# Residual sums kept in PSUM accumulators, and two norms of one layer under one root, in a four-layer gated transformer kernel

## What was changed

Each accumulation that ends in the residual sum now has the residual placed into its accumulators by matmuls with the identity, ahead of the products: four matmuls of 128x256 after the two with zeros, and in layer 2's FFN four more with the identity times the gate for the inner residual. The gate goes into the routing weights (layers 1 to 3), into layer 0's product of gate and up, and into the linear attention's mixed values. The norm behind these accumulations (after the FFNs of layers 0 and 2, and after layer 2's linear attention) reads its statistics from PSUM, the first half while the second is still summed; the sums are copied to x by ScalarE. After the self-attention the squares of the RMS norm are taken by ScalarE from PSUM. Layer and RMS norm ahead of the self-attention share their statistics and one call for both roots. The zero matmuls of an FFN move ahead of the router, and the placement stands between the norm's transposes and the wait for its output. The result is stored in two halves. The diff, cut:

```diff
+def place_in_sums(nc, c, bank, ident, src, first=True):
+
+    if first:
+        for half in range(2):
+            nc.tensor.matmul(c.ps[:, bank + half, :], c.zero_bf[:, 0:P], c.zero_bf[:], start=True, stop=True,
+                             skip_group_check=True)
+    for t in range(TT):
+        nc.tensor.matmul(c.ps[:, bank + t // 2, (t % 2) * D:(t % 2 + 1) * D], ident, src[:, t, :],
+                         start=False, stop=True, skip_group_check=True)
...
+        self.roots = TT if second is None else 2 * TT
...
         if self.rms:
-            for t in range(TT):
-                settle(dve, own, V.tensor_tensor_reduce(
-                    out=self.square[:], in0=src[:, t, :], in1=src[:, t, :], scale=1.0, scalar=0.0,
-                    op0=ALU.mult, op1=ALU.add, accum_out=self.moments[:, t, 1:2]))
+            c = self.c
+
+            def copy_sums(half):
+                V.tensor_copy(flat(src[:])[:, half * 2 * D:(half + 1) * 2 * D], c.ps[:, c.sum_bank + half, :])                    .then_inc(c.x_added.sem, 1)
+            dve.wait_ge(c.sum_seen.sem, c.sum_seen.at(1))
+            copy_sums(0)
...
+            c, marks = self.c, []
+
+            def statistics(t):
+                if self.live and t % 2 == 0:
+                    c.sum_ready(dve, t // 2)
+                done = V.bn_stats(self.stats[:, t, :], c.sum_of(t) if self.live else src[:, t, :])
+                if self.live and t % 2 == 1:
+                    done.then_inc(c.sum_seen.sem, 1)
+                    marks.append((c.sum_seen.sem, c.sum_seen.at(t // 2 + 1)))
+                else:
+                    marks.append((own.sem, own.up(done)))
+
+            def aggregate(t):
+                dve.wait_ge(*marks[t])
+                return own.up(V.bn_aggr(self.moments[:, t, :], self.stats[:, t, :]))
+            statistics(0)
+            for t in range(1, TT):
+                statistics(t)
+                aggregate(t - 1)
+            dve.wait_ge(own.sem, aggregate(TT - 1))
+            if self.second is not None:
+                own.up(V.tensor_scalar(self.var[:, TT:2 * TT], self.moments[:, :, 1], 1.0 + self.second,
+                                       self.eps * self.second, ALU.mult, ALU.add))
+                dve.wait_ge(own.sem, own.n)
+            V.tensor_scalar(self.var[:, 0:TT], self.moments[:, :, 1], self.eps, None, ALU.add)\
+                .then_inc(self.var_ready.sem, 1)
+            if self.live:
+                c.x_ready(dve)
...
+        if self.second is not None:
+            for t in range(TT):
+                V.tensor_scalar(self.first_out[:, t, :], src[:, t, :], self.moments[:, t, 0:1], self.rstd[:, t:t + 1],
+                                ALU.subtract, ALU.mult).then_inc(self.first_done.sem, 1)
...
+    def squares(self, act):
+
+        for t in range(TT):
+            if t % 2 == 0:
+                self.c.sum_ready(act, t // 2)
+            self.nc.scalar.activation(self.dst[:, t, :], self.c.sum_of(t), ACT.Square,
+                                      accum_out=self.moments[:, t, 1:2])                .then_inc(self.c.sum_seen.sem if t % 2 else self.squared.sem, 1)
...
-        settle(dve, own, V.memset(weight[:, :, E:E + 1], 1.0))
+        settle(dve, own, V.tensor_copy(weight[:, :, E:E + 1], self.gate.unsqueeze(2).broadcast_to([P, TT, 1])))
...
-        settle(dve, own, V.tensor_tensor(weight[:, :, 0:E], prob[:], inv[:].unsqueeze(2).broadcast_to([P, TT, E]),
-                                         ALU.mult))
+        settle(dve, own, V.scalar_tensor_tensor(out=weight[:, :, 0:E], in0=prob[:], scalar=self.gate,
+                                                in1=inv[:].unsqueeze(2).broadcast_to([P, TT, E]), op0=ALU.mult,
+                                                op1=ALU.mult))
...
-            norm.tensor(pe, wait=context is None)
+            norm.tensor(pe, wait=False)
             if context is not None:
                 context.values(pe)
-                norm.ready(pe)
+            if beside is not None:
+                pe.wait_ge(beside.kept.sem, beside.kept.at(3))
+            place_in_sums(nc, c, 4, c.ident[:], c.x)
+            if residual is not None:
+                pe.wait_ge(gated_ready.sem, gated_ready.at(1))
+                place_in_sums(nc, c, 4, gated_ident[:], residual, first=False)
+            norm.ready(pe)
             if not fp4:
                 norm.features_kept(pe)
                 router.score(pe)
-            if beside is not None:
-                pe.wait_ge(beside.kept.sem, beside.kept.at(3))
-            for bank in (4, 5):
-                nc.tensor.matmul(ps[:, bank, :], c.zero_bf[:, 0:P], c.zero_bf[:], start=True, stop=True,
-                                 skip_group_check=True)
...
+                    if final and t % 2:
+                        last.then_inc(summed.sem, 1)
+                if not final:
+                    last.then_inc(downed.sem, 1)
...
+            if residual is not None:
+                norm.squares(act)
...
+                nc.scalar.activation(gated_ident[:], c.ident[:], ACT.Identity, scale=c.gate[:, gate:gate + 1])\
+                    .then_inc(gated_ready.sem, 1)
...
+            for half in range(2 if seen_first else 1):
+                act.wait_ge(summed.sem, summed.at(half + 1))
+                if seen_first:
+                    act.wait_ge(seen.sem, seen.at(half + 1))
+                nc.scalar.copy(flat(c.x[:])[:, half * 2 * D:(half + 1) * 2 * D], ps[:, 4 + half, :]).then_inc(added.sem, 1)
...
-                product = hidden if fp4 else acted_buf
-                V.tensor_tensor(product[:, p, :], acted_buf[:, p, :], ps[:, 2 * p + 1, :], ALU.mult)\
-                    .then_inc(multiplied.sem, 1)
+                if fp4:
+                    V.scalar_tensor_tensor(out=hidden[:, p, :], in0=acted_buf[:, p, :], scalar=factor[:],
+                                           in1=ps[:, 2 * p + 1, :], op0=ALU.mult, op1=ALU.mult)\
+                        .then_inc(multiplied.sem, 1)
...
-            if residual is not None:
-                settle(dve, own, V.scalar_tensor_tensor(out=flat(c.x[:]), in0=flat(residual[:]), scalar=factor[:],
-                                                        in1=flat(c.x[:]), op0=ALU.mult, op1=ALU.add))
-            dve.wait_ge(downed.sem, downed.at(J))
-            for t in range(TT):
-                V.scalar_tensor_tensor(out=c.x[:, t, :], in0=ps[:, 4 + t // 2, (t % 2) * D:(t % 2 + 1) * D],
-                                       scalar=factor[:], in1=c.x[:, t, :], op0=ALU.mult, op1=ALU.add)\
-                    .then_inc(added.sem, 1)
-            dve.wait_ge(added.sem, added.at(TT))
-        c.x_updated(added)
+            if not seen_first:
+                dve.wait_ge(summed.sem, summed.at(2))
+                V.tensor_copy(flat(c.x[:])[:, 2 * D:4 * D], ps[:, 5, :]).then_inc((added_too if last else added).sem, 1)
...
+            pe.wait_ge(with_bias.sem, with_bias.at(1))
+            place_in_sums(nc, c, 6, c.ident[:], biased)
...
+            nc.scalar.activation(mixedT[:, 0, :], ps[:, 4, :], ACT.Identity, scale=c.gate[:, 2:3])\
+                .then_inc(back_act.sem, 1)
+            for half in range(2):
+                act.wait_ge(seen.sem, seen.at(half + 1))
+                nc.scalar.copy(flat(c.x[:])[:, half * 2 * D:(half + 1) * 2 * D], ps[:, 6 + half, :]).then_inc(added.sem, 1)
...
+            bo = c.rows[:, ROW["bo"]:ROW["bo"] + D].unsqueeze(1).broadcast_to([P, TT, D])
+            V.scalar_tensor_tensor(out=biased[:], in0=bo, scalar=c.gate[:, 2:3], in1=c.x[:], op0=ALU.mult, op1=ALU.add)\
+                .then_inc(with_bias.sem, 1)
...
-            bo = c.rows[:, ROW["bo"]:ROW["bo"] + D]
-            for t in range(TT):
-                dve.wait_ge(projected.sem, projected.at(2 * (t // 2) + 2))
-                settle(dve, own, V.tensor_tensor(biased[:, t, :], ps[:, 6 + t // 2, (t % 2) * D:(t % 2 + 1) * D], bo,
-                                                 ALU.add))
-                V.scalar_tensor_tensor(out=c.x[:, t, :], in0=biased[:, t, :], scalar=c.gate[:, 2:3],
-                                       in1=c.x[:, t, :], op0=ALU.mult, op1=ALU.add).then_inc(added.sem, 1)
...
-            for norm in norms:
-                norm.tensor(pe)
-            for i in range(2):
-                nc.tensor.matmul(ps[:, ACC + i, :], c.zero_bf[:, 0:P], c.zero_bf[:], start=True, stop=True,
-                                 skip_group_check=True)
+            norm.tensor(pe)
...
+            pe.wait_ge(norm.first_done.sem, norm.first_done.at(TT))
+            place_in_sums(nc, c, ACC, c.ident[:], z)
...
-            norms[0].gpsimd(pool)
-            norms[1].gpsimd(pool, root_only=True)
-            pool.wait_ge(norms[1].normed.sem, norms[1].normed.at(TT))
+            norm.gpsimd(pool)
+            pool.wait_ge(norm.normed.sem, norm.normed.at(TT))
             rest(0, 0, 0, QKV, qkv_top, qkv_cut)
-            norms[1].gpsimd_cut(pool)
...
```

(85 more changed lines are left out.)

60 lines of the change are left out of this document (32 added, 28 removed).

## The computation

```python
def _layernorm(x, eps=1e-05):
    m = jnp.mean(x, axis=-1, keepdims=True); v = jnp.var(x, axis=-1, keepdims=True)
    return (x - m) / jnp.sqrt(v + eps)
def rmsnorm(x, w):                       # eps 1e-6
    return x * rsqrt(mean(square(x)) + EPS) * w
# layer i:
x = x + g_xattn[i] * xattn_i(_layernorm(x), ctx)
x = x + g_ffn[i] * ffn_i(_layernorm(x))
# ffn of layer 2, z its input, which is _layernorm(x):
z2 = z + self_attention(rmsnorm(z, ln1_w))
out = z2 + moe(rmsnorm(z2, ln2_w))
```

## The kernel as it stood

| | |
|---|---|
| time, median of 3 runs | 917.53 us (917.47 to 918.4) |
| the profiled execution's own time | 919.44 us |
| its span in the profile | 917.7 us |
| TensorE (PE) busy | 779.9 us (85%) |
| VectorE (DVE) busy | 549.2 us (60%) |
| ScalarE (ACT) busy | 298.1 us (32%) |
| GpSimd (POOL) busy | 248.4 us (27%) |
| chain that ended last, by engine | PE 39%, DVE 8%, issue 6% |

### Profiler output for the unedited kernel

One profiled execution on the slowest core, in us unless ns is written; L12 is line 12 of the kernel. 1 busy time (PEld: TensorE's weight loads), 2 busy tenths in 40 slices (PEclk: granted clock), 3 DMA queues, 4 the chain that ended last, 5 costly groups with the idle time before them and its releaser, 6 DMA issues.

```text
span 917.7 us, 13314 instructions
## 1 busy us (share of the span) xinstructions
PE 779.9 (85%) x4610; PEld 587.7 (64%) x4610; DVE 549.2 (60%) x1231; ACT 298.1 (32%) x511; POOL 248.4 (27%) x149
## 2 busy tenths in 40 slices
PE   5999797899789999569999995899996689638996
PEld 3667686454578866358888884688884233326885
DVE  4577875677565562435655656565555688465554
ACT  1234221555433202133434422333320366412331
POOL 2505331300235316032222311245540100023440
PEclk9999999899979999879999998899997799956999
DMA  9601267000322001251111001222220000002210
GB/s 323 170 1 51 49 83 91 1 3 2 100 78 86 23 1 38 61 194 46 48 46 46 11 0 45 78 86 86 86 68 19 0 2 2 1 23 70 86 51 23
DMA packets 23116, 52.25 MB, mean 57 GB/s; under 512 B 3235, under 2 KB 7715, under 8 KB 23075
## 3 DMA queue, kind: packets, MB, share of 16 engines
q1 hardware_dynamic: 23075, 51.71, 20.6%
HBM read 49.01 MB, written 2.49 MB: 56 GB/s over the span
## 4 chain that ended last, share of the span: by engine, by line
PE 39%; DVE 8%; issue 6%; DMA 1%; POOL 1%; ACT 1%; SPq 1%; DVEq 0%; POOLq 0%; ACTq 0%
PE ps L893 13%; PE ps L902 6%; PE ps L1841 2%; PE ps L1804 2%; PE ps L1830 2%; PE ps L1757 2%; PE ps L1759 2%; PE ps L1758 2%; DMA l3x_q_stack<-l3x_m_turned 1%; PE ps L352 1%; PE ps L880 1%; DVE l2a_mix_top L1997 1%; DVE l2a_mix_rest L1999 1%; PE ps L1816 1%; SPq L1204 1%
## 5 line engine op out<-in xcount | busy, mean ns | idle before, releaser
L978 POOL TENSOR_TENSOR l2f_w_rest<-slots,l2f_w_top 128x768 fp32r<-128x768 f32 x25 | 52.6, 2107 | 62.3 <-ACT l2f_w_top L934 50.2
L1878 POOL TENSOR_TENSOR l2a_w_rest<-l2a_w,l2a_w_top 128x1536 fp32r<-128x1536 f32 (+1 forms) x16 | 37.9, 2376 | 113.4 <-ACT l2a_w_top L1906 111.5
L352 PE MATMUL ps<-ident,h 128*128 128x128 f32 x80 | 17.0, 382 | 48.0 <-DVE h L314 32.3
L1371 DVE TENSOR_REDUCE l3x_top<-ps 128x1 f32<-128x512 f32 x64 | 43.3, 690 | 15.3 <-PE ps L1235 15.1
L1371 DVE TENSOR_REDUCE l1x_top<-ps 128x1 f32<-128x384 f32 x64 | 39.1, 623 | 17.0 <-PE ps L1239 16.8
L352 PEld LDWEIGHTS ps<-ident,h 128*128 128x128 f32 x80 | 13.8, 204 | 49.9 <-DVE h L314 24.5
L978 POOL TENSOR_TENSOR l0f_w_rest<-slots,l0f_w_top 128x768 fp32r<-128x768 f32 x16 | 32.2, 2024 | 47.7 <-ACT l0f_w_top L934 47.7
L893 PE MATMUL ps<-h_top,l2f_w_top 128*128 128x512 f32 x100 | 44.5, 445 | 0.0
L978 POOL TENSOR_TENSOR l3f_w_rest<-slots,l3f_w_top 128x768 fp32r<-128x768 f32 x16 | 32.9, 2062 | 40.2 <-ACT l3f_w_top L934 38.7
L1991 DVE COPY l_kT<-ps 128x384 f32<-128x384 f32 x32 | 16.4, 553 | 42.4 <-PE ps L1816 42.4
L1024 DVE TENSOR_TENSOR l2f_acted<-l2f_acted,ps 128x512 f32<-128x512 f32 x25 | 17.2, 687 | 40.4 <-PE ps L893 40.4
(11 more groups left out here) (490 smaller groups left out, 2391.4 us busy)
## 6 DMA issues: line engine op xcount, KB each, us to landing
slots<-in_moe_w SPq DMA_DIRECT2D x55, 384.0 KB, 3.1
l2a_w<-in_l2a_w SPq DMA_DIRECT2D x8, 768.0 KB, 4.4
k_stack<-in_fp_w SPq DMA_DIRECT2D x8, 384.0 KB, 11.9
k_stack<-l0x_k_bounce SPq DMA_DIRECT2D x12, 256.0 KB
l2a_w<-in_l2a_w SPq DMA_DIRECT2D x8, 256.0 KB, 3.2
z<-in_fp_s SPq DMA_DIRECT2D x4, 384.0 KB
k_stack<-in_fp_s SPq DMA_DIRECT2D x4, 384.0 KB
l0x_k_bounce<-l0x_k_parts SPq DMA_DIRECT2D x3, 512.0 KB, 5.2
```

What stands on the lines that cost most here:

```text
L352: last = self.nc.tensor.transpose(self.c.ps[:, k, t * P:(t + 1) * P], piece, self.c.ident[:])
L978: nc.gpsimd.tensor_tensor(w_rest[:, slot, :], slots[:, slot, :], w_top[:, slot, :], ALU.subtract)\
L1371: V.tensor_reduce(top[:, 2 * b + half, h:h + 1], ps[:, bank, 0:width], AX.X, ALU.max)\
L1878: nc.gpsimd.tensor_tensor(w_rest[:, slot, lo:hi], w[:, slot, lo:hi], w_top[:, slot, lo:hi], ALU.subtract).then_inc(cut.sem, 2)
```

## Measured

Run time went down by 1.5%.

The changed kernel took 903.36 us in the median of 4 runs (901.45 to 905.89), the kernel before 917.96 us beside it (917.47 to 920.62). The ratio is 0.9845, with a 95% interval of 0.9818 to 0.9873: 14.6 us faster by the medians. The profiled execution took 905.89 us with a span of 903.8 us, the slowest of the four, so the trace shows 13.9 us. TensorE is busy for 786.9 us instead of 779.9, VectorE for 541.4 instead of 549.2.

A forecast was written before the change was run, and what follows sets the result against it. Between stages one chain from last matmul through update, statistics and norm to transposes sets the time while TensorE idles. 4.8 + 2.0 + 4.3 + 1.8 - 1.3 + 1.7 + 3.5 = 16.8, less 0.8: 16 us saved, 901.5 us, range 895 to 909.

The forecast's parts named there:

- Handovers into attention 1 and 3: Into attention of layers 1 and 3: update leaves the path, half the statistics run under the last matmuls; about 2.4 us each.
- The end: At the kernel's end: the residual sum is complete in PSUM and half the statistics run early; 1 us saved.
- The entry of layer 2: At the entry of layer 2: update off the path, half the statistics under the last matmuls; 1 us saved.
- Start of self-attention: Second norm leaves the path, weights' cast and first remainder come last; TensorE starts near 394.3 instead of 398.65, 4.3 us earlier.
- End of self-attention: Behind self-attention: the adds (1.42 us) go and the squares move to ScalarE; 1.8 us saved.
- Price of placement: Placement matmuls: 0.34 us each, 1.3 us a stage, 2.7 with eight, mostly in idle time; 1.3 us paid in self-attention.
- The 0.8 us for the gate: Layer 0's FFN: the gate, now multiplied in the hidden product, costs 0.8 us.
- The clock: TensorE's clock stays up: 1.7 us gained at linear attention's output projection, 3.5 over three routers and first tiles behind them.

## Review

### Why the prediction was right, and which of its steps missed

The main cause of the 14.6 us is that the handovers between stages became shorter: the residual update left the chain, and the statistics moved forward. The last product used to be followed by the gated update in SBUF (1.66 us) and by all statistics (1.40 us); now the sum is complete in PSUM, half the statistics run beside the last products, and the copy to x runs on ScalarE beside VectorE's other half. In the two traces the handovers into attention 1, attention 3, the self-attention, layer 2's FFN, the linear attention's entry and the end fell by 3.15, 3.27, 3.38, 1.17, 0.30 and 1.90 us, 13.2 us together, of 13.9. With the placement matmuls left out, so that their cost and the clock that they kept up were both gone, the kernel took 902.05 us, as little as the whole change (903.36), with the routers back at 0.50: the gain lies in the handovers. Matmuls with zeros alone, which fill the gap ahead of the routers in the kernel before, made it 6.4 us faster, so a clock gain exists by itself; but the 14.6 us do not need it. With the statistics taken from the copied x it took 907.58 us, so reading the sums in PSUM is worth about 4 us of it (in the traces 1.2 us into each of two attentions and 1.3 into the self-attention). At the two attentions the write of the normalised rows came 5.4 us after the last product before, 4.0 with the update gone but the statistics taken from the copied x, and 2.8 in the changed kernel: 1.4 us for the update and 1.2 for the statistics.

The prediction said 901.5 us, within 895 to 909, from a sum of handovers (12.9 us), the cost of placing the residual and the gate (2.1 us) and a gain by TensorE's clock (5.2 us). Step by step:

- Handovers into attention 1 and 3, forecast at 2.4 us each: right mechanism, 3.2 us measured. The shorter gap also let part of the transposes run at the higher clock: ahead of attention 3 the eight took 1.43 us instead of 1.97.
- The end, forecast at 1 us: 1.90 measured. The first half of the result is copied and sent while the last products run (the DMAs are issued at 900.05 and 900.88, the last product starts at 899.84). The entry of layer 2, also forecast at 1 us, gave 0.30, since other work of TensorE and VectorE stands between the update and the norm there.
- Start of self-attention, forecast at 4.3 us because the weights' load, cast and remainder would come last: 3.38 us, and they do come last (TensorE waits 5.46 us for GpSimd's remainder). The size missed because the forecast took a third of the 8.10 us of three remainders, 2.7 us, for the first. The three differ in size, and the first took 3.43 us in the changed kernel. And the step named the vanished second norm as the source; that part missed. With the two norms in sequence again and all else of the change kept, DMA issue to first product took 10.46 us instead of 9.74, and the kernel 901.72 us, no slower. So the early statistics alone bring most of it, 2.66 of 3.38 us. On the kernel before, the shared root alone reached 9.65 us, but only with z written late; with z written first it took 12.78 us against 13.12, since VectorE's z write met GpSimd's remainder. The two parts of the change buy largely the same microseconds: 2.7 us with the one alone, 3.5 with the other, 3.4 with both. One root for both norms is not free either: GpSimd's call took 1.67 us for eight values a partition, 1.04 for four.
- End of self-attention, forecast at 1.8 us: the write of h came 2.68 us earlier by its distance from the last product. But of that only 1.17 us reached the router: its input was ready at 566.81, and 16 placement matmuls stood in its way from 564.44 to 568.35, where the forecast had them fit mostly into idle time.
- Price of placement, forecast at 1.3 us for four: mis-sized. The forecast took the projection's 16 recorded matmuls as 16 products; they are 8 products of two instructions each. Four placements are 8 instructions and 1.89 us at the full clock. Ahead of the projection the stretch grew by 2.13 us where nothing was booked, in self-attention by 1.25, to the end of layer 0's FFN by 2.13 (placement and gate together, where 0.8 was booked for the gate). That is 5.5 us in this pair of traces instead of 2.1. The 0.8 us for the gate had no row behind it, and no run shows it: without the placement and with the gate the FFN of layer 0 ended at 152.06 us, and in four kernels with neither at 152.38 to 153.01. With both it ended at 153.48 to 155.02 in three. Of the 2.13 us ahead of the projection, 1.7 are not the placement itself: the 16 transposing matmuls before it took 3.33 us at a granted clock of 0.56 in the changed kernel's trace, and the two with zeros behind them 0.94. In the run with the two norms in sequence, with the same placement there, these took 1.97 us at 1.00 and 0.59, and the stretch grew by 0.46 us only.
- The clock: the projection's 16 instructions fell from 5.38 us at 0.69 to 3.69 at 1.00, as forecast (1.7 us), and the stretch ahead of it grew by 2.13, so the two together brought nothing in this trace; with the two norms in sequence they brought 1.2 us. The three routers fell from about 3.6 us at 0.50 to 1.95, 1.85 and 1.92 at 1.00. The forecast booked 3.5 us there, and router to last down product did shorten by 4.17 us over the three FFNs. That agreement is partly luck. In layer 2 only 0.44 of 1.75 us were left: TensorE is done with the gate and up products sooner and waits longer for VectorE's routing (from the router's end to the first down product 11.4 us in both traces), and behind the first down product the clock stood at 0.58 for 5 us, where the kernel before had 1.00. And two kernels with the FFNs of the kernel before, their routers at 0.50, needed 275.5 and 275.4 us for the three stretches, less than the 277.5 of the changed kernel and the 281.7 of the kernel before. In these two the clock did not fall behind the first down product in any of the three stages, while in the kernel before it fell in two. The kernel with the two norms in sequence, routers at 1.00 and 0.60 to 0.69 behind the first down product, needed 275.4 us as well. Filler matmuls alone, on the kernel before, made it 6.4 us faster by the medians (ratio 0.9933, 0.9904 to 0.9962) while their trace shows both sides: routers at 1.95 and 1.96 us in layers 1 and 2 (3.06 in layer 3), then 0.66 to 0.70 behind the first down product. What the clock is worth in these stages therefore stays open; that a gain at the router can be lost again behind it is shown.

So of the 16 us forecast, the two traces show 13.2 - 5.5 + 1.7 + 4.2 = 13.6 of their 13.9 us (the rest is 0.3 us each way from attentions 1 and 3 to their routers and 0.35 us of update behind the projection). Placement was 3.4 us dearer than booked; the handovers gave 0.3 us and the clock 0.7 us more. The handovers' 13.2 against 12.9 us hides misses of both signs (+1.6 at the attentions, +0.9 at the end, -0.7 at the entry of layer 2, -0.9 and -0.6 around the self-attention), so that their sum agrees is luck, and so in part is the clock's.

The Trainium skill, in TensorE: Matmul & The Clock Gate, section What's actually happening, says that half rate is the default state and activity releases it. These traces agree: 0.50 in the router behind an idle gap, 1.00 with the gap filled, 0.50 again without the placement.

### What to carry to other kernels

Where a stage ends in an accumulation and the next begins with a norm, put the residual into the accumulator in time and read the statistics there: the update and half the statistics leave the chain, about 3 us at each of three handovers here, and 0.3 us where TensorE had other work. Ask of every part of such a change whether another part buys the same microseconds already; once the statistics came early, the shared root was worth 0.7 us at its handover and nothing in the kernel's time. And count the matmuls that a placement adds as the trace records them, and look where the engine that they keep awake must wait next.

### What the runs showed of the hardware that was not expected

- VectorE's writes from SBUF to SBUF stretched where GpSimd's subtraction of SBUF tiles ran: four z writes took 1.38 us alone, 4.49 us where the subtraction began 0.66 or 0.84 us after their start (in two kernels), and 6.02 us fully beside it. In the first of these the write that began behind the subtraction's start took 3.52 us instead of 0.41 and ended 0.14 us after it. In the same stretch VectorE's operations on PSUM kept their time (0.75 us for h_top in both). The Trainium skill, in SBUF — State Buffer, section SBUF: two separate sides, says that VectorE in a two-port mode and GpSimd take a shared port pair in turn, each for a whole instruction; the traces agree with a wait of that kind, and no run here shows the mode.
- In 11 FFN stages the router ran at a granted clock of 0.89 to 1.00 (all in the changed kernel, in the one with statistics from SBUF and in the one with the two norms in sequence, and two of three in the one with filler matmuls). Every one of them had a granted clock of 0.50 to 0.69 in the 5 us behind its first down product. Of the 13 others in the eight traces, 8 had 1.00 there.
- The same kernel before took 909.84 to 919.92 us in 19 runs, and the stretch from FFN 3's router to its last down product took 84.01 us in its trace against 81.3 in two kernels that are the same there. The clock behind the first down product, 0.66 against 1.00, goes with it.
